# ProductKeys: turning the one-hots in two halves, a later hold of GpSimd, and two products of the last tile on VectorE

## What was changed

`turn_pe` is called twice a tile: with side 1 (the second side's one-hots, which need no counts) behind head 2, and with side 0 behind head 3, instead of both sides alternating behind head 4. Side 1 waits for the first of the two one-hot instructions alone. GpSimd's hold stands ahead of head 6 instead of head 5. The products of blocks 58 and 61 (heads 2 and 5 of the last tile) are made by VectorE, and GpSimd leaves them out. ScalarE negates the maxima in a function of its own, ahead of the cast of the indices; for tile 1 it makes the totals and the chosen set before the copy of score block 5 and before the exponentials.

```diff
--- before.py
+++ after.py
@@ -440,13 +440,14 @@
 
 
     EARLY = ALL_NT - GT
-    TURN = 4
+    TURNS = (2, 3)
     GATE = 0
+    OWN = (58, 61)
     OUT, Y, BACK, STATS, APPLY, FORTH = 8 * GT + 4, 8 * GT + 14, 8 * GT + 15, 8 * GT + 16, 8 * GT + 17, 8 * GT + 18
 
     DVE_STEPS = ((0,), (1,), (), (2,), (), (3,), (4, 5))
     POOL_STEPS = ((), (), (0,))
-    HOLD = 5
+    HOLD = 6
 
     RING, SIMS = 6, NT - 2
 
@@ -561,7 +562,8 @@
             self.down_pe(pe, i)
             if self.sim_after(i):
                 self.sim_pe(pe, self.sim_after(i))
-        self.turn_pe(pe, 0)
+        self.turn_pe(pe, 0, 1)
+        self.turn_pe(pe, 0, 0)
         pe.wait_ge(net["p_gelu"], self.DOWNS)
         self.rank_pe(pe, 0)
         self.rank_pe(pe, 1)
@@ -575,8 +577,8 @@
                 self.sum_pe(pe, t, h)
                 if self.OUT <= i < self.OUT + 8:
                     self.out_pe(pe, 0, i - self.OUT, 1)
-                if h == self.TURN and t + 1 < NT:
-                    self.turn_pe(pe, t + 1)
+                if h in self.TURNS and t + 1 < NT:
+                    self.turn_pe(pe, t + 1, 1 - self.TURNS.index(h))
                 if i == self.BACK:
                     pe.wait_ge(net["p_nqT_copied"], t + 2)
                     net.norm_pe_back(pe, LN[1])
@@ -602,26 +604,29 @@
         dve.tensor_tensor(out=self.xc[:, 0:self.EARLY, :], in0=net.x[:, 0:self.EARLY, :],
                           in1=bc(net.bank[4][:, 0:P], 1, self.EARLY), op=ALU.subtract).then_inc(net["p_centred"], 1)
 
-    def turn_pe(self, pe, t):
-
-        net = self.net
-        if t == 0:
-            pe.wait_ge(net["p_sim_copied"], self.LAST)
-            pe.wait_ge(net["p_rank_ident"], 1)
-        if t:
-            pe.wait_ge(net["p_nqT_copied"], t)
-        if PH * (t - 1) + self.TURN > self.BACK:
-            pe.wait_ge(net["normed"], LN[1] + 1)
-        pe.wait_ge(net["p_routed"], t + 1)
+    def turn_pe(self, pe, t, side):
+
+        net = self.net
+        if side:
+            if t == 0:
+                pe.wait_ge(net["p_sim_copied"], self.LAST)
+                pe.wait_ge(net["p_rank_ident"], 1)
+            if t:
+                pe.wait_ge(net["p_nqT_copied"], t)
+            if PH * (t - 1) + self.TURNS[0] > self.BACK:
+                pe.wait_ge(net["normed"], LN[1] + 1)
+            pe.wait_ge(net["p_onehot"], 2 * t + 1)
+        else:
+            pe.wait_ge(net["p_routed"], t + 1)
+        rows = slice(side * 64, side * 64 + 64)
         for c in range(4):
             for j in range(PTOP):
-                for s in range(2):
-                    rows = slice(s * 64, s * 64 + 64)
-                    mm = pe.matmul(net.bank[2][rows, c * P:(c + 1) * P],
-                                   self.onehot[:, s * PH + 2 * c:s * PH + 2 * c + 2, :, j],
-                                   self.rank_ident[:, j if s else PTOP - 1, :],
-                                   start=(j == 0), stop=(j == PTOP - 1), skip_group_check=True)
-        mm.then_inc(net["p_nqT"], 1)
+                first = side * PH + 2 * c
+                mm = pe.matmul(net.bank[2][rows, c * P:(c + 1) * P], self.onehot[:, first:first + 2, :, j],
+                               self.rank_ident[:, j if side else PTOP - 1, :],
+                               start=(j == 0), stop=(j == PTOP - 1), skip_group_check=True)
+        if not side:
+            mm.then_inc(net["p_nqT"], 1)
 
     def sum_pe(self, pe, t, h):
 
@@ -752,17 +757,19 @@
         self.factors_act(act, 0)
         self.turned_act(act, 0)
         self.sim_act(act, 3)
+        self.negate_act(act, ch, 1)
         self.index_act(act, 1)
-        self.exp_act(act, ch, 1)
         self.sim_act(act, 4)
-        self.sim_act(act, 5)
         self.total_act(act, ch, 1)
         self.chosen_act(act, 1)
+        self.sim_act(act, 5)
+        self.exp_act(act, ch, 1)
         self.sim_act(act, 6)
         self.sim_act(act, 7)
         self.factors_act(act, 1)
         self.turned_act(act, 1)
         for t in range(2, NT):
+            self.negate_act(act, ch, t)
             self.index_act(act, t)
             self.exp_act(act, ch, t)
             self.total_act(act, ch, t)
@@ -794,6 +801,11 @@
         act.wait_ge(net["p_sim"], t + 1)
         act.activation(self.sim[:, t % self.SIMS, :], net.bank[self.sim_bank(t)], ACT.Copy).then_inc(net["p_sim_copied"], 1)
 
+    def negate_act(self, act, ch, t):
+
+        act.wait_ge(self.net["p_top"], t + 1)
+        ch.link(act.activation(self.negtop, self.top[:, :, 0], ACT.Copy, scale=-1.0))
+
     def exp_act(self, act, ch, t):
 
         net = self.net
@@ -801,8 +813,6 @@
             act.wait_ge(net["p_diffs"], 1)
             act.activation(self.ed[:, 0, :], flat(self.dd), ACT.Exp).then_inc(net["p_ed"], 1)
             return
-        act.wait_ge(net["p_top"], t + 1)
-        ch.link(act.activation(self.negtop, self.top[:, :, 0], ACT.Copy, scale=-1.0))
         if t >= 2:
             act.wait_ge(net["p_pairs"], PH * (t - 1))
         for c in range(PC):
@@ -912,7 +922,12 @@
                     net.norm_dve_stats(dve, ch, LN[1])
                 elif i == self.APPLY:
                     net.norm_dve_apply(dve, LN[1])
-                dve.wait_ge(net["p_pairs"], i + 1)
+                if i in self.OWN:
+                    dve.wait_ge(net["p_factors"], t + 1)
+                    dve.wait_ge(net["p_summed"], i - self.RING + 1)
+                    ch.link(self.product(dve, t, h))
+                else:
+                    dve.wait_ge(net["p_pairs"], i + 1 - sum(k < i for k in self.OWN))
                 dve.wait_ge(net["p_ranks"], i + 1)
                 weights = self.wgt[:, i % self.RING, :]
                 dve.scalar_tensor_tensor(out=weights, in0=net.pairs[(2, 0)[h % 2]][:, :], scalar=8.0, in1=weights,
@@ -1000,6 +1015,14 @@
         pool.tensor_tensor(out=self.dd, in0=sim, in1=self.top[:, :, 0:1].broadcast_to([P, PC, PKEYS]),
                            op=ALU.subtract).then_inc(net["p_diffs"], 1)
 
+    def product(self, engine, t, h):
+
+        ed = self.ed[:, t % 2, :].rearrange("p (c v) -> p c v", c=PC)
+        fx = self.fx[:, t % 2, :].rearrange("p (h v) -> p h v", h=PH)
+        e = self.wgt[:, (t * PH + h) % self.RING, :].rearrange("p (x y) -> p x y", x=PKEYS)
+        return engine.tensor_tensor(out=e, in0=bc(fx[:, h, :], 2, PKEYS), in1=bc(ed[:, PH + h, :], 1, PKEYS),
+                                    op=ALU.mult)
+
     def pool(self, pool, ch):
 
         net = self.net
@@ -1018,15 +1041,13 @@
             pool.wait_ge(net["p_factors"], t + 1)
             for h in range(PH):
                 i = t * PH + h
+                if i in self.OWN:
+                    continue
                 if i >= self.RING:
                     pool.wait_ge(net["p_summed"], i - self.RING + 1)
                 if h == self.HOLD and t + 1 < NT:
                     pool.wait_ge(net["p_routed"], t + 2)
-                ed = self.ed[:, t % 2, :].rearrange("p (c v) -> p c v", c=PC)
-                fx = self.fx[:, t % 2, :].rearrange("p (h v) -> p h v", h=PH)
-                e = self.wgt[:, i % self.RING, :].rearrange("p (x y) -> p x y", x=PKEYS)
-                pool.tensor_tensor(out=e, in0=bc(fx[:, h, :], 2, PKEYS), in1=bc(ed[:, PH + h, :], 1, PKEYS),
-                                   op=ALU.mult).then_inc(net["p_pairs"], 1)
+                self.product(pool, t, h).then_inc(net["p_pairs"], 1)
                 if i == self.STATS + 2:
                     net.norm_pool(pool, LN[1])
                 for u, step in self.step_at(i, self.POOL_STEPS):
```

## The program it belongs to

```python
q = jnp.einsum('bnd,de->bne', x, w_q)
q = (q - mean) * jax.lax.rsqrt(var + BN_EPS) * bn_gamma + bn_beta      # over all tokens
q = q.reshape(b, n, 2, H, KD).transpose(2, 0, 1, 3, 4)                 # H = 8, KD = 128
sim = jnp.einsum('pbnhd,hkpd->pbnhk', q, keys)                         # 32 keys a side
sx, ix = jax.lax.top_k(sim[0], TOPK)                                   # TOPK = 8
sy, iy = jax.lax.top_k(sim[1], TOPK)
all_scores = (sx[..., :, None] + sy[..., None, :]).reshape(b, n, H, TOPK * TOPK)
all_indices = (ix[..., :, None] * NUM_KEYS + iy[..., None, :]).reshape(b, n, H, TOPK * TOPK)
scores, pk = jax.lax.top_k(all_scores, TOPK)
indices = jnp.take_along_axis(all_indices, pk, axis=-1)
h = gelu_new(jnp.einsum('bnd,bnhkd->bnhk', x, down_embed[indices]))
h = jax.nn.softmax(scores, axis=-1) * h
out = jnp.einsum('bnhk,bnhkd->bnd', h, up_embed[indices])
```

## The kernel as it stood

| | |
|---|---|
| median of 3 runs | 922.28 us (921.29 to 922.42) |
| the profiled execution | 923.98 us, span of its slowest core 922.2 us |
| spans of the 8 cores | 914.8 to 922.2 us |
| busy shares of the span | TensorE 87%, VectorE 61%, ScalarE 36%, GpSimd 33% |
| the part of the span with L918 | 113.1 to 296.2 us |
| L1028, GpSimd, product of a head | x64, mean 1956 ns |
| L918, VectorE, weights of a head | x64, mean 1214 ns |
| L980, VectorE, one-hots of a side | x16, median 1219 ns |
| L634, TensorE, sum of a head | x512, mean 289 ns, one each 130 ns |

### Its profile

The page is one execution under the profiler, slowest core; times in us unless marked ns, Lnnn a source line. Parts: engine busy times, 40 slices in busy tenths (PEclk is TensorE's granted clock), DMA queues, the critical chain, the costliest instruction groups (busy, mean ns, idle before and its releaser), DMA issues.

```text
span 922.2 us, 11474 instructions; the slowest of 8 cores (914.8 to 922.2 us)
## 1 busy us (share of the span) xinstructions
PE 803.2 (87%) x3936; PEld 411.5 (45%) x3936; DVE 562.9 (61%) x1702; ACT 330.9 (36%) x694; POOL 301.0 (33%) x231
## 2 busy tenths in 40 slices
PE   6889767777979999989999998887899989999966
PEld 3456335655657434344433333343344334434433
DVE  1776579999896563852343355667888433532555
ACT  2344644333330011013343362353455754323222
POOL 0002447777667571761000500301000014434310
PEclk9999889999989999999999999989999999999877
DMA  8100500000000500003000042133012000000200
GB/s 256 51 1 25 176 1 1 1 1 2 1 1 1 196 1 0 1 1 116 3 0 1 4 74 34 22 73 62 1 58 100 2 1 0 0 1 0 92 0 6
DMA packets 16628, 31.55 MB, mean 34 GB/s; under 512 B 4926, under 2 KB 13486, under 8 KB 15150
## 3 DMA queue, kind: packets, MB, share of 16 engines
q1 hardware_dynamic: 15802, 30.72, 11.9%
q0 software_dynamic: 768, 0.10, 0.1%
HBM read 28.91 MB, written 1.70 MB: 33 GB/s over the span
## 4 chain that ended last, share of the span: by engine, by line
PE 60%; DVE 21%; issue 8%; POOL 4%; ACT 4%; DMA 2%; SPq 0%; POOLq 0%; DVEq 0%; ACTq 0%
PE banks L1482 6%; PE banks L1497 5%; DVE work L918 4%; PE banks L2281 4%; DVE late_weights L2122 3%; PE banks L1918 3%; PE banks L2282 3%; PE banks L2325 3%; PE banks L1896 3%; PE banks L634 3%; PE banks L620 3%; PE banks L1877 3%; DVE work L980 2%; PE banks L700 2%; PE banks L1129 2%
## 5 line engine op out<-in xcount | busy, mean ns | idle before, releaser
L1028 POOL TENSOR_TENSOR work<-work 128x1024 f32<-128x1024 f32 x64 | 123.0, 1956 | 57.2 <-DVE work L984 48.8
L2122 DVE TENSOR_REDUCE late_weights<-banks 128x1 f32<-128x512 f32 (+3 forms) x192 | 94.9, 550 | 17.7 <-PE banks L1879 14.4
L1944 ACT ACTIVATE work<-banks 128x1024 f32<-128x1024 f32 (+3 forms) x96 | 73.7, 809 | 60.3 <-PE banks L1898 45.4
L918 DVE SCALAR_TENSOR_TENSOR work<-banks,work 128x1024 f32<-128x1024 f32 x64 | 76.8, 1214 | 20.0 <-PE banks L700 12.1
L1548 ACT ACTIVATE work<-banks,expert_weights 128x512 f32<-128x512 f32 x68 | 46.3, 686 | 91.4 <-PE banks L1482 91.3
L238 POOL TENSOR_TENSOR rstd<-variance_eps,constants 128x4 f32<-128x4 f32 (+1 forms) x17 | 17.0, 998 | 181.5 <-DVE variance_eps L222 181.5
L634 PE MATMUL banks<-constants,work 128*128 128x128 f32 x512 | 72.4, 289 | 3.7 <-DVE expert_weights L932 3.6
L700 PE MATMUL banks<-work 128*128 128x512 bf16 x128 | 41.4, 409 | 39.1 <-DVE work L918 38.3
L1482 PE MATMUL banks<-xT,expert_weights 128*128 128x512 f32 x136 | 74.4, 632 | 0.7 <-ACT work L1548 0.7
L634 PEld LDWEIGHTS banks<-constants,work 128*128 128x128 f32 x512 | 64.3, 150 | 20.0 <-issue 11.1
L2246 POOL DMA_DIRECT2D work<-late_weights x24 | 12.7, 534 | 180.5 <-DVE late_weights L2119 140.0
(11 more groups left out here) (343 smaller groups left out, 1533.3 us busy)
## 6 DMA issues: line engine op xcount, KB each, us to landing
expert_weights<-in_e_w SPq DMA_DIRECT2D x2, 2176.0 KB
late_weights<-in_t_tw SPq DMA_DIRECT2D x1, 2048.0 KB, 8.8
work<-split_q SPq DMA_DIRECT2D x32, 64.0 KB
expert_weights<-in_t_tw SPq DMA_DIRECT2D x1, 2048.0 KB, 9.1
work<-split_k SPq DMA_DIRECT2D x8, 192.0 KB
expert_weights<-in_e_wg SPq DMA_DIRECT2D x1, 1152.0 KB, 7.7
expert_weights<-in_e_wu SPq DMA_DIRECT2D x1, 1152.0 KB, 11.2
expert_weights<-in_e_wd SPq DMA_DIRECT2D x1, 1152.0 KB, 11.8
```

The costliest lines, as they stand in the source:

```text
L918: dve.scalar_tensor_tensor(out=weights, in0=net.pairs[(2, 0)[h % 2]][:, :], scalar=8.0, in1=weights, op0=ALU.is_gt, op1=ALU.mult).then_inc ...
L1028: pool.tensor_tensor(out=e, in0=bc(fx[:, h, :], 2, PKEYS), in1=bc(ed[:, PH + h, :], 1, PKEYS), op=ALU.mult).then_inc(net["p_pairs"], 1)
L1944: act.activation(self.e[:, n % 2, 2 * pair:2 * pair + 2, lo:GW], net.pairs[2 + pair][:, :].rearrange("p (q t) -> p q t", q=2)[:, :, lo:GW] ...
L2122: dve.reduce_max(self.m[:, r, 2 * it + half, h:h + 1], bank[:, 0:width], AX.X).then_inc(net["f_unit_read"], 1)
```

## Expected

VectorE was taken to set the pace, busy nearly all of a 23 us tile. Gains of 3.2, 6.4 and about 3 us made 12.6 us; less 3 us charged, 912.5 us after rounding, range 908.5 to 917.5 us.

## On the chip

The edit cost 1.2% of the run time.

The changed kernel takes 933.76 us (median of 4 runs, 932.66 to 935.02) against 922.35 us: 1.0122 times as long, 95% interval 1.0101 to 1.0143, or 11.4 us more. The forecast was 912.5 us, with a range of 908.5 to 917.5 us.

What follows compares the result with a forecast made beforehand.

Steps and rivals of the forecast that it cites:

- The step that failed: Later tiles' 4.03 us turn: halved, about 2 us runs during VectorE's one-hots with TensorE idle, the rest a head earlier.
- The 6.4 us taken off for the turns: VectorE's six waits for rank products, outside the last turn, sum to about 6.4 us; all of it taken off.
- ScalarE's order: First tile: totals and chosen set made after score block 4 instead of 5, about 3.2 us sooner; 3.2 us off.
- The hold: GpSimd's extra product before the hold reaches some 0.6 us into one-hots in about 6 tiles; 3 us charged.
- The tail: Behind the last turn: about 3 us off VectorE's 4.51 us wait; its two products (about 2.4 us) take GpSimd off the end.
- the sum of 12.6 less 3: Whole kernel: 12.6 us of gains, less 3 us charged for GpSimd's product reaching into the one-hots.
- The strongest way to a slower time: Every tile: product blocks one-hots 1.92 us (13 us), half-turns load weights unoverlapped; about 925 us; slower 0.06.

## Review

### Why the prediction was wrong

**The main cause.** The change takes the 64 small matmuls that turn the one-hots apart by side. Before, products of the two sides alternated, and each side has its own 64 of the array's 128 columns; two neighbours ran side by side, a pair every 0.12 us, 4.03 us for 64. After, 32 products of one side follow one another, one every 0.12 us, and each half takes 4.03 us. Every tile pays 3.4 to 4 us more of TensorE. Separating the sides in the kernel before, with nothing else changed, cost 25 us (948.22 against 923.5 us); putting the alternating piece back into the changed kernel removed the loss (ratio 1.0015, 0.9992 to 1.0039); and keeping the halves in time but alternating the column halves within each (which mixes the sides, so the output is no longer the reference's) made a half 2.11 us and turned the loss of 1.2% into a gain of 0.44% (918.9 against 923.5 us). Exchanging the loops, so that neighbours write other columns of PSUM but still use one half of the array, changed nothing (4.03 us a half). The Trainium skill, "TensorEngine Tiling (Array Packing)", section "Key Properties", says that different tiles, here two of 64 columns each, can execute LdWeights and Matmul in parallel; the starts in pairs, 0.001 to 0.007 us apart, agree. Which part of the 0.12 us is the load of weights and which the product no run here takes apart.

**The step that failed.** The forecast said of the turning products: "halved, about 2 us of them run while VectorE makes one-hots (2.35 us for both) and TensorE is idle, and the rest comes a head earlier". I took half of the products for half of 4.03 us; a half took all of 4.03 us. The profile before had the warning: one matmul lasts 284 ns and one weight load 215 ns, but 64 end in 4.03 us, 0.063 us each, and the loop went `for s in range(2)` innermost, into rows 0 to 63 and 64 to 127 by turns. The 6.4 us taken off for the turns became more waiting: between the first weights and the last turn VectorE waited 10.7 us ahead of its weights instead of 5.5 us (medians over the cores). The forecast also left out the first turn, which stands on the path with both halves in a row: 7.42 instead of 4.03 us, and VectorE's first weights came 3.5 us later over the cores.

**What the parts did on VectorE's way.** Medians over the 8 cores, us; the last column is the kernel with halves whose products alternate between the column halves.

| | before | after | alternating halves |
|---|---|---|---|
| first weights start | 111.7 | 115.2 | 112.7 |
| waits ahead of weights, up to the last turn | 5.5 | 10.7 | 1.2 |
| the same in the last three heads ahead of the last tile, around the last turn | 5.7 | 5.3 | 2.6 |
| wait for the chosen set | 4.9 | 1.4 | 2.3 |
| one-hots held up | 0.0 | 2.6 | 3.7 |
| VectorE's own two products | 0.0 | 2.6 | 2.6 |
| start of VectorE's last multiplication of the stage | 294.5 | 305.9 | 290.6 |

The rows above the last account for 10.0 of the 11.4 us by which the changed kernel is later at the end of the stage, and for 2.7 of the 3.9 us by which the alternating one is earlier; the rest I did not place. Some of the held-up one-hots belong to the slow halves too: with the alternating piece put back and the later hold kept, 0.4 us of them was left.

**ScalarE's order: right where it acts, too large at the end.** Forecast: 3.2 us off, since the totals no longer wait for score block 5. In tile 0 head 3 caught up 3.9 us on head 0, and the wait for the chosen set fell from 5.2 to 1.2 us. Alone in the kernel before, that part was worth 1.3 us at the end (interval 0 to 2.5), and what took the rest stays open.

**The hold: the mechanism was right, its size was not what mattered.** Forecast: about 3 us, from some 0.6 us in each of about 6 tiles (which would be 3.6 us). In the changed kernel it was 2.6 us on the slowest core, all in one tile: a GpSimd product that had begun at 155.13 us ran until 157.08 us, the one-hot begun at 156.21 us ended 1.1 us behind that, at 158.18 us; the product begun at 157.03 us ended at 159.98 us, and the second one-hot again 1.1 us behind, at 161.07 us. They took turns. The Trainium skill, "SBUF — State Buffer", section "SBUF: two separate sides", calls the port pair that the two share an exclusive lock: between a GpSimd instruction that reads SBUF and a VectorE one with two SBUF inputs, as the one-hots have, the one that starts first gets it for the whole instruction. These four times agree. With the hold put back, 0.8 us of it was left, and the kernel still took 933.75 us against 921.87 us: the hold did not make the loss.

**The tail: the wait could be shortened, the two products cost more than they gave.** Forecast: about 3 us off the 4.51 us that VectorE waited behind the last turn, and GpSimd's products off the end. In the changed kernel VectorE waited 4.14 us for the second half alone. With alternating halves the waits around the last turn did fall by 3.1 us, from 5.7 to 2.6 us. But VectorE's two products (1.22 and 1.37 us) then took most of it back, and the forecast had charged nothing for them: core 2 entered head 0 of the last tile 8.3 us ahead of the kernel before and left it 6.0 us ahead, with a step back of 1.3 us at each product. They had little to win: before, GpSimd held up the last two heads on two of the eight cores, by 1.1 us in all; on the others, the slowest among them, TensorE set the end at 1.3 us a head. So even with the missing mechanism granted, the sum of 12.6 less 3, that is 9.6 us, was too large: 4.1 us was measured, interval 2.8 to 5.4 us. No run has VectorE's two products alone, so what they are worth by themselves stays open.

**The risk was named but priced too low.** The strongest way to a slower time joined one-hots held up in every tile with "single halves of the turn loading weights unoverlapped". Halves that no longer run side by side made the whole loss by themselves, and I gave slower times 0.06 together. The recorded starts of the kernel before, two at a time, beside the loop order, would have asked the question.

### What to carry to other kernels

Small matmuls that use half of the array's columns are cheap in pairs: keep neighbours in different halves, and before a group is split by output rows, read from the trace whether two start at a time. A half of such a group then costs as much as the whole. Add up the waits of an engine over all that it waited for before two kernels are compared, since the last releaser of one and the same wait can change. A change that starts work sooner is worth what is left of the lead at the end of the stage, which is measured with that part alone.

### What the runs showed of the hardware

- Products of 64 columns of weights with 128 columns of bf16 followed one another every 0.12 us in one half of the array's columns, whether the other half was idle or did the same: 4.03 us for 32 of one half or for 64 alternating, 2.11 us for 32 alternating, 7.42 us for 64 in sequence.
- Adding up twice running in the same place in PSUM cost nothing measurable: a half took 4.03 us with ranks inner or outer.
- VectorE's bf16 one-hots (1.22 us alone) and GpSimd's products (1.95 us alone) took 2.97 and 2.94 us when each waited for the other. So it was with two f32 products in the last tile: GpSimd's took 2.78 us when VectorE's had begun 0.25 us ahead of it.
